# Eight cores, attention with sampled keys and a mixture of experts: the experts' biases as one product of the transposed gates per batch element, added by GpSimd, instead of one product in each of eight jobs

## The chip, the cores and the metric

The kernel runs on the 8 cores of one Trainium2 chip. Each core has 8 batch elements of its own, and the cores exchange nothing. The metric is the device time of the slowest core in microseconds, as the median of several runs.

## The reference, cut to what matters

An attention block with sampled positions comes first (not touched by the change). Its output goes through a layernorm and into eight experts, of which the two with the highest weights count for each row:

```python
x = x + attention(layernorm(x), ctx)             # x: 64 x 256 x 256
n = layernorm(x)
w = softmax(n @ W_router.T + b_router)           # 8 experts
gate = w where w is among the two largest of its row, else 0
out = x + sum over e of gate[e] * (n @ W_experts[e].T + b_experts[e])
```

The sum of the biases is a small product by itself: `gate` (256 x 8) times `b_experts` (8 x 256).

## The kernel before

Every engine has its own list of instructions and waits on semaphores. The lists are merged from the stages of all eight batch elements by a table, `PLAN`, with differences for single elements in `DIFFER`: each stage of element n stands at the moment 20 n + its number, and each engine's block walks through all moments and issues what is due (`due(stage, s)`). Stages of up to four or five elements are thus interleaved: while element n is in its experts, n + 2 and n + 3 are in their attention. Nothing but this table sets the order.

The attention makes most of the instructions: `spread_out` and `bound` (TensorE, VectorE) or `fetch`, `relu`, `cap` (SyncE's DMA queue, ScalarE) make interpolation matrices, `gather` multiplies them with keys and values (`gather_ps`), `score`, `weights`, `times_v`, `add_values` (GpSimd), `fold` and `project` finish it.

The experts of one element are eight jobs, j = 0 to 7: the row half t = j % 2 and the pair of experts c = j // 2. A job (`expert`) makes a 128 x 512 product for two experts in one PSUM bank. It begins with the biases: `pick[:, c, :]`, a table of ones and zeros, times `be_rows`, 96 rows of bfloat16 in which the eight biases stand in three parts (`setup_biases` splits them once at the start, on VectorE). Six products of `mx_hi`, `mx_lo` with `we_hi`, `we_lo` follow (`expert`, L1743). The jobs 2 and 3 are read out by ScalarE with the gate as scale (`weigh_job`, L1033) into `part`, which GpSimd adds to the output tile `stream` (`add_parts`, L861); the other six by VectorE, which accumulates in `acc` (L1368), added by `add_experts` (GpSimd, L867), after which the element is stored. Elements 0 to 4 use two banks, `expert_ps`; 5 to 7 have those of `spread_ps` as well. Ahead of the jobs stand the transposes (L1706), the copy `mx_t_out` (ScalarE, L1014), the router (L1715), the split into `mx_hi` and `mx_lo` (L1298, L1020, L829), and on VectorE some fifteen small instructions to the `gate` (L1356).

At the start, the first `queries` (L1695) need `wq_lo` (L1412), and VectorE makes it behind the first positions and behind `setup_biases` (L1432 to L1440).

Of the kernel before, what the change touches and what calls it, by code (L numbers as in the profile page):

```python
# [24 lines left out]
ALU = mybir.AluOpType  # L25
# [59 lines left out]
def constants():  # L85
# [39 lines left out]
    pick = np.zeros((BIAS_ROWS, NE // EJ, P), np.float32)  # L125
    for n in range(NE // EJ):
        pick[[n, 32 + n, 64 + n], n, :] = 1
# [14 lines left out]
def rows(dram, n):  # L142
# [6 lines left out]
    "norm_stats": -63, "norm": -72.75, "norm_apply": -64, "x_transpose": -58, "xn_t_out": -49.75, "xn_split": -52,  # L149
    "xn_upper": -45, "xn_lower": -64, "offsets": -43, "position_start": -42, "position_turns": -38.25,  # L150
    "position_modulo": -38.25, "position_below": -54, "position_wrap": -37.5, "position": -39, "position_hi": -35.75,
    "position_rest": -34.25, "position_mid": -35, "position_low": -31, "context": -40.25, "context_out": -40.75,
    "keys_values": (-37.25, -36), "differences": -33.5, "queries": (-34.75, -34.25), "queries_out": (-33.75, -31.75),
    "spread": (-27, -26, -24.5, -21, -15.25, -12, -8, -5), "bound": (-26.25, -25, -21, -18, -12, -9.75, -4.75, -3.25),
    "fetch": (-35, -33, -30, -28.25, -24, -22.75, -20.75, -20.5, -17.5, -17.25, -16.5, -14),
    "relu": (-30, -28.5, -24.5, -23, -21.25, -18.75, -18.25, -17.25, -12.5, -12.25, -11, -8.25),
    "cap": (-28.75, -22.75, -20, -19, -19, -18.25, -18, -16.75, -12.5, -10.25, -6.25, -3.75),
    "gather": (-24.75, -24, -18.75, -16.25, -16.25, -11.75, -11.75, -6.5, -5, -0.25), "gather_out": (-18, -8.75, -2.25),
    "times_q": (-4.25, 4.25, 5.5), "load": -40, "store_ix": -37.5, "positions": -29.5, "head_weights": 21.5,
    "load_stream": 34.25, "store": 112.25, "score": (2.75, 3.25, 3.75, 4.25), "soft_top": 4.25, "soft_less": 5.25,  # L160
    "exponentials": 5.5, "soft_total": 10.75, "soft_inverse": 11, "soft_weights": 13.25, "prob_hi": 15.5,
    "prob_rest": 19.25, "prob_mid": 17.25, "prob_low": 22,
    "weights": (25.5, 26.75, 29.25, 30.75, 33.75, 36.75, 39.5, 40, 41.5, 42),
    "times_v": (25.25, 27.5, 29, 30, 35.25, 37.25, 39.5, 40.75, 43.5, 44.25),
    "add_values": (28.5, 30.25, 32, 36.5, 39, 41.25, 44.75, 45.75), "fold": 51.5, "project": (48, 51.75),
    "residual": 44, "finish": 52, "moe_stats": 52.75, "moe_moments": 54.25, "moe_norm": 57.25, "moe_apply": 57.25,
    "moe_transpose": 61.25, "mx_t_out": 64.75, "mx_split": 63.25, "mx_upper": 82.5, "mx_lower": 64, "router": 81.25,
    "logits_add": 67, "logits_max": 69, "logits_less": 70, "moe_exponentials": 70.5, "moe_total": 70.75,
    "moe_inverse": 71.75, "moe_weights": 74.25, "best": 74.75, "chosen": 75, "others": 75.75, "gate": 76.25,
    "expert": (69, 72, 83, 83.75, 85.25, 85.5, 86.25, 91),  # L170
    "weigh_job": (78.5, 78.5, 82.25, 83.25, 86.5, 87.25, 88.75, 91.5), "add_parts": (83.75, 85), "add_experts": 85.5,
    "key_out": (-24.25, -21.25, -12.75, -11.25, -9, -1.75, 0.25),
# [4 lines left out]
        "setup_spread": (-50, -48.25, -45.75, -39.5, -39.5, -39.5, -37.5, -35.25, -30.75, -18.25), "load_first": -58.75,  # L177
        "load_router": -59.25, "load_experts": (-60, -57.75, -43, -38), "load_tables": -19, "setup_parts": -39.25,
        "setup_keep": -59.75, "setup_positions": -57.5, "setup_positions_out": -60, "setup_queries": -48.25,
        "setup_queries_hi": -46.25, "setup_differences": -52, "setup_biases": -51.25,  # L180
        "setup_experts": (-46.25, -39.75, -39, -14.25), "setup_experts_hi": (-42.5, -32.75, -24, -14),
        "setup_experts_lo": (-48.5, -43, -21.75, -17), "norm_stats": -58.25, "norm": -58, "norm_apply": -58,
        "x_transpose": -58.75, "xn_t_out": -60, "xn_split": -53.5, "xn_upper": -56.25, "xn_lower": -53.25,
        "offsets": -57.5, "position_start": -57, "position_turns": -54.25, "position_modulo": -54,
        "position_wrap": -53.25, "position": -47.75, "position_hi": -46.75, "position_rest": -51.5,
        "position_mid": -46.75, "position_low": -51.25, "context": -55.25, "context_out": -59.75,
        "keys_values": (-54.25, -51.75), "differences": -51.75, "queries": (-51, -45.25), "queries_out": (-42.5, -39),
        "spread": (-43.25, -37, -34.25, -30.25, -28.75, -26.5, -24.75, -21.75, -19.75, -17.75),
        "bound": (-42, -39.25, -36.5, -26.75, -26.25, -25.75, -23.5, -19, -18.25, -17),
        "fetch": (-54, -45.25, -42.25, -42.25, -39.75, -38.25, -34.25, -34.25, -30, -29.75),  # L190
        "relu": (-40.5, -36, -32.5, -30, -28.5, -24, -22.25, -19.5, -17.25, -17.25),
        "cap": (-35, -31.5, -31.5, -29.75, -25.75, -22, -20.75, -19, -17, -15.25),
        "gather": (-35.5, -34, -29, -27.5, -26, -24.75, -21.5, -19, -17.75, -13.25),
        "gather_out": (-25.75, -17.5, -14.5), "times_q": (-44, -27.5, -25.5), "store_ix": -58.75, "positions": -47.25,
        "head_weights": -5.5, "load_stream": -3.5, "store": 61, "score": (-11.75, -11.75, -11.75, -11.5),
        "soft_top": -9.75, "soft_less": -9.75, "exponentials": -10, "soft_total": -7.25, "soft_inverse": -6.75,
        "soft_weights": -5.5, "prob_hi": -7.75, "prob_rest": -5.25, "prob_mid": -6.75, "prob_low": -3.5,
        "weights": (-3, -0.5, 3.5, 5, 7.25, 8.75, 11, 15, 15.75, 17),
        "times_v": (-0.75, 2.25, 4.25, 5.5, 7.25, 11, 11.25, 14, 14.75, 16.5),
        "add_values": (-10, -5.5, 0, 3.5, 3.75, 5.5, 8.75, 17.75), "fold": 19, "project": (22.25, 22.5),  # L200
        "residual": -11.25, "finish": 24.25, "moe_stats": 25, "moe_moments": 25.25, "moe_norm": 22.25,
        "moe_apply": 26.75, "moe_transpose": 27.25, "mx_t_out": 27.75, "mx_split": 29.75, "mx_upper": 33,
        "mx_lower": 36.75, "router": 28.75, "logits_add": 30.75, "logits_max": 31.75, "logits_less": 32.5,
# [194 lines left out]
def gathers(b):  # L398

    return b.n + 3 < B  # L400


def program(nc, ins, out_d):
    (x, ctx, mask_t, wq_il, wq, woff, bq_il, bq_col, boff_col, wkv, bkv, wo, bo, wr, br, we, be, cons_d, setup_d, spread_d,
     weigh_d, pick_d) = ins
    with ExitStack() as es:
# [1459 lines left out]
```

## Time and profile before

| | |
|---|---|
| median of 3 runs | 405.87 us (404.49 to 406.4) |
| the profiled execution, its own time | 405.87 us |
| its span on the slowest core (core 5) | 404.3 us; the eight cores 396.8 to 404.3 us |
| TensorE busy | 347.4 us (86%) |
| VectorE busy | 329.9 us (82%) |
| ScalarE busy | 276.4 us (68%) |
| GpSimd busy | 203.7 us (50%) |

The span is the time from the core's first to its last instruction; 1.6 us of the execution lie around it. The duration that the profile gives one matmul holds the time in which the next one already streams behind it. What a matmul costs its engine is read from the distance of the starts.

### The profile page before, as it was taken

Reading aid. Unit: us, or ns where it says so; the run is one execution under the profiler, and the core shown is the slowest. Engines: PE = TensorE matmul, PEld = TensorE weight load, DVE = VectorE, ACT = ScalarE, POOL = GpSimd, SP = SyncE. Lnnn points to the kernel's source line nnn. Section 1 sums busy time; section 2 is a strip of 40 time slices with the busy share of each in tenths; the row PEclk is TensorE's granted clock in tenths of the full one; section 3 lists DMA queues with packets and bytes.
Section 4 is the critical chain, followed back from the end, with each engine's and each line's share of the span. In section 5 each row is a group of like instructions: output and inputs, shape, how many; then the busy total and the mean of one; then the engine's idle time right before and its main releaser. Section 6 shows DMA issues by size and latency. Waiting matters only on the chain.

```text
span 404.3 us, 10290 instructions; the slowest of 8 cores (396.8 to 404.3 us)
## 1 busy us (share of the span) xinstructions
PE 347.4 (86%) x3054; PEld 222.0 (55%) x3054; DVE 329.9 (82%) x728; ACT 276.4 (68%) x384; POOL 203.7 (50%) x191
## 2 busy tenths in 40 slices
PE   2436978988888899999999999999989997989794
PEld 2215335544445566665566556656755664756563
DVE  2268889989899899899999969889988787898553
ACT  0117899999699879787969769988999961211110
POOL 2013066425735576295735825791477645648313
PEclk9985899999999999999999999999999998999979
DMA  5446869468556944648566656756666600110000
GB/s 166 137 147 156 320 203 310 155 231 233 185 156 184 240 183 120 212 137 223 167 163 238 199 150 215 221 138 223 196 203 221 205 12 2 38 28 27 1 28 27
DMA packets 29502, 64.69 MB, mean 160 GB/s; under 512 B 6918, under 2 KB 15910, under 8 KB 29448
## 3 DMA queue, kind: packets, MB, share of 16 engines
q1 hardware_dynamic: 28634, 64.01, 51.1%
q8 instruction: 26, 0.43, 0.4%
q14 instruction: 28, 0.23, 0.2%
q10 hardware_dynamic: 814, 0.02, 0.1%
HBM read 60.16 MB, written 2.49 MB: 155 GB/s over the span
## 4 chain that ended last, share of the span: by engine, by line
PE 54%; issue 15%; DVE 14%; ACT 6%; DMA 5%; POOL 3%; ACTq 1%; DVEq 1%; SPq 0%; POOLq 0%
PE expert_ps L1743 14%; PE gather_ps L1581 11%; PE spread_ps L1562 3%; DVE prod_v L1249 3%; PE misc L1636 3%; PE spread_ps L1743 3%; PE misc L1603 3%; PE misc L1679 3%; PE misc L1622 3%; PE expert_ps L1738 3%; PE misc L1695 2%; DMA clip_r<-units_ix 2%; DMA boff_sb<-in_boff_col 2%; DVE gathered L1195 2%; ACT clip_r L921 2%
## 5 line engine op out<-in xcount | busy, mean ns | idle before, releaser
L921 ACT ACTIVATE clip_r<-clip_r,cons 128x1024 f32<-128x1024 f32 x96 | 108.6, 1149 | 4.3 <-DMA clip_r<-units_ix 4.2
L927 ACT ACTIVATE clip_r<-clip_r 128x1024 f32<-128x1024 f32 x96 | 100.1, 1056 | 0.9
L847 POOL TENSOR_TENSOR sum_v<-sum_v,prod_v 128x512 f32<-128x512 f32 x56 | 73.1, 1315 | 32.2 <-DVE prod_v L1249 31.9
L1099 DVE TENSOR_SCALAR clip_d<-spread_ps 128x1024 f32<-128x1024 f32 x64 | 77.9, 1218 | 6.6 <-PE spread_ps L1562 6.4
L1581 PE MATMUL gather_ps<-clip_r,dkv 128*32 128x256 f32 x768 | 57.8, 390 | 5.2 <-ACT clip_r L927 3.7
L839 POOL TENSOR_TENSOR gathered<-gathered,q_x 128x512 f32<-128x512 f32 x24 | 30.8, 1288 | 55.5 <-ACT gathered L938 48.3
L1743 PE MATMUL expert_ps<-we_hi,mx_lo 128*128 128x512 f32 x104 | 52.1, 501 | 0.0
L1562 PE MATMUL spread_ps<-pos,spread 128*128 128x256 bf16 x256 | 39.8, 279 | 8.9 <-DVE clip_d L1099 8.4
L1249 DVE TENSOR_TENSOR prod_v<-misc,gathered 128x512 f32<-128x512 f32 x56 | 38.3, 683 | 7.6 <-PE misc L1603 6.8
L1743 PE MATMUL expert_ps<-we_hi,mx_hi 128*128 128x512 f32 x104 | 42.0, 404 | 0.0
L1743 PE MATMUL expert_ps<-we_lo,mx_hi 128*128 128x512 f32 x104 | 42.0, 404 | 0.0
L1195 DVE TENSOR_TENSOR gathered<-gather_ps,q_x 128x512 f32<-128x512 f32 x56 | 38.1, 680 | 4.1 <-PE gather_ps L1581 3.9
L1368 DVE SCALAR_TENSOR_TENSOR acc<-expert_ps,gate,acc 128x256 f32<-128x256 f32 x68 | 32.6, 481 | 10.4 <-PE expert_ps L1743 5.5
L1581 PE MATMUL gather_ps<-clip_d,dkv 128*32 128x256 f32 x512 | 40.4, 383 | 0.0
L1562 PEld LDWEIGHTS spread_ps<-pos,spread 128*128 128x128 bf16 x256 | 22.2, 100 | 27.8 <-issue 24.7
L1581 PEld LDWEIGHTS gather_ps<-clip_r,dkv 128*32 128x32 f32 x768 | 18.5, 108 | 28.5 <-issue 24.4
L1603 PE MATMUL misc<-pr_part,weigh 128*128 128x256 bf16 x140 | 27.3, 276 | 5.0 <-DVE prod_v L1249 4.0
L861 POOL TENSOR_TENSOR stream<-stream,part 128x512 f32<-128x512 f32 x16 | 20.8, 1302 | 17.1 <-ACT part L1033 16.2
L1581 PEld LDWEIGHTS gather_ps<-clip_d,dkv 128*32 128x32 f32 x512 | 17.7, 111 | 10.5 <-issue 0.8
L1603 PEld LDWEIGHTS misc<-pr_part,weigh 128*128 128x128 bf16 x140 | 9.3, 98 | 24.8 <-issue 24.1
L1743 PEld LDWEIGHTS expert_ps<-we_hi,mx_hi 128*128 128x128 f32 x104 | 20.1, 193 | 4.8
L1743 PEld LDWEIGHTS expert_ps<-we_hi,mx_lo 128*128 128x128 f32 x104 | 20.4, 196 | 3.8 <-issue 0.7
(148 smaller groups left out, 661.7 us busy)
## 6 DMA issues: line engine op xcount, KB each, us to landing
clip_r<-units_ix SPq DMA_DIRECT2D x96, 512.0 KB, 5.0
x_sb<-in_x SPq DMA_DIRECT2D x8, 256.0 KB, 5.8
gathered<-in_we SPq DMA_DIRECT2D x4, 512.0 KB, 9.0
stream<-in_x SPq DMA_DIRECT2D x8, 256.0 KB, 4.8
out<-stream SPq DMA_DIRECT2D x8, 256.0 KB, 3.3
ctx_sb<-in_ctx SPq DMA_DIRECT2D x8, 120.0 KB, 5.5
pr_part<-pr_parts SPq DMA_DIRECT2D x24, 40.0 KB, 1.9
wkv_sb<-in_wkv SPq DMA_DIRECT2D x1, 512.0 KB, 7.4
```

What stands on the lines that cost most here:

```text
L839: nc.gpsimd.tensor_tensor(both, both, keyed(b, m), ALU.mult).then_inc(prod_k_done, 1)
L847: nc.gpsimd.tensor_tensor(s, s, prod_v[:, (m - HP) % VB, :], ALU.add).then_inc(sum_v_done[m % HP], 1)
L921: nc.scalar.activation(clip_of(b, u), clip_of(b, u), ACT.Relu, bias=rowc(R_RAMP), scale=-1.0).then_inc(relu_done, 1)
L927: nc.scalar.activation(clip_of(b, u), clip_of(b, u), ACT.Relu, bias=1.0, scale=-1.0).then_inc(cap_done, 1)
L1099: nc.vector.tensor_scalar(clip_of(b, u), spread_ps[:, :], 0.0, 1.0, ALU.max, ALU.min).then_inc(bound_done, 1)
L1195: nc.vector.tensor_tensor(flat(gathered[b.par][:, 2 * m:2 * m + 2, :]), gather_ps[m % 2][:, :], flat(keyed(b, m)), ALU.mult).then_inc(keye ...
L1249: nc.vector.tensor_tensor(into, weights_ps(b, m), flat(gathered[b.par][:, 2 * m:2 * m + 2, :]), ALU.mult).then_inc(prod_v_done, 1)
L1368: nc.vector.scalar_tensor_tensor(acc[:, t, :], product, gate[:, t, e:e + 1], acc[:, t, :], ALU.mult, ALU.add).then_inc(expert_done, 1)
L1562: mm = nc.tensor.matmul(spread_ps[:, j * Q:(j + 1) * Q], spread[:, GH * ROW_UNITS.index(u) + j, :], pos[b.par][:, :], start=True, stop=True)
L1581: mm = nc.tensor.matmul(gather_ps[u // 2 % 2][32 * j:32 * j + 32, u % 2 * Q:(u % 2 + 1) * Q], dkv[b.par][:, 32 * h:32 * h + 32], clip_of(b ...
L1603: mm = nc.tensor.matmul(weights_ps(b, m)[:, u % 2 * Q:(u % 2 + 1) * Q], weigh[:, u % HG, :], pr_part[:, :, u // HG, :], start=True, stop=True)
L1743: mm = nc.tensor.matmul(job_ps(b, j), xs[:, d, t * P:(t + 1) * P], ws[:, d, EJ * c * OUT_D:EJ * (c + 1) * OUT_D], start=False, stop=(n == ...
```

## The change: one product of the gates per element

The first product of each job is gone, and the six others begin the accumulation. In its place, for each element: VectorE splits the gates into an upper part, twice, and a rest (`gate_split`, two instructions); TensorE transposes them to 96 x 128 (`gate_turn`), ScalarE copies that to SBUF (`gate_out`), TensorE multiplies it with the bias rows, now 96 x 512 for both row halves (`gate_bias`), ScalarE copies the 128 x 512 result to `bias` (`bias_out`), and GpSimd adds it to `stream` (`add_bias`) ahead of `add_experts`. The products use the bank `expert_ps1` for elements 0 to 4, so that job 1 of the next element waits for `bias_out`, and `gather_ps0` for 5 to 7. `setup_biases` has three instructions instead of five. The biases come by six small DMAs of 8 rows instead of one of 96, behind one that clears `gate_parts` instead of loading `pick`.

```diff
@@ loads
-        moe_loads = [(flat(pick[:, :, :]), pick_d.bitcast(BF16)), (be_sb, be)]
+        moe_loads = [(flat(gate_parts[:, :, :]).bitcast(BF16), pick_d.bitcast(BF16))]
+        for first in (0, 32, 64):
+            for t in range(QT):
+                moe_loads.append((be_sb[first + NE * t:first + NE * (t + 1), t * OUT_D:(t + 1) * OUT_D],
+                                  bass.AP(be.tensor, 0, [[OUT_D, NE], [1, OUT_D]])))
@@ GpSimd
+            def add_bias(b):
+                pool.wait_ge(bias_done, b.n + 1)
+                pool.wait_ge(parts_added, EJ * (b.n + 1))
+                s = flat(stream[b.n % XB][:, :, :])
+                nc.gpsimd.tensor_tensor(s, s, flat(bias[:, :, :]), ALU.add).then_inc(bias_added, 1)
@@ ScalarE
+            def gate_out(b):
+                act.wait_ge(turn_full, b.n + 1)
+                if b.has(1):
+                    act.wait_ge(bias_full, b.n)
+                nc.scalar.copy(gate_t[:, :], bias_bank(b)[0:BIAS_ROWS, 0:P]).then_inc(turn_done, 1)
+            def bias_out(b):
+                act.wait_ge(bias_full, b.n + 1)
+                if b.has(1):
+                    act.wait_ge(bias_added, b.n)
+                nc.scalar.copy(flat(bias[:, :, :]), bias_bank(b)).then_inc(bias_done, 1)
@@ VectorE
+            def gate_split(b):
+                dve.wait_ge(gate_done, b.n + 1)
...
+                nc.vector.tensor_scalar(gate_parts[:, 0:2, 0:QT * NE].bitcast(U32), both.broadcast_to([P, 2, QT * NE]).bitcast(U32),
+                                        UPPER, None, ALU.bitwise_and).then_inc(gate_split_done, 1)
+                dve.wait_ge(gate_split_done, 2 * b.n + 1)
+                nc.vector.tensor_tensor(gate_parts[:, 2:3, 0:QT * NE], both, gate_parts[:, 0:1, 0:QT * NE], ALU.subtract
+                                        ).then_inc(gate_split_done, 1)
@@ TensorE
+            def gate_turn(b):
+                pe.wait_ge(gate_split_done, 2 * (b.n + 1))
...
+                nc.tensor.transpose(bias_bank(b)[0:BIAS_ROWS, 0:P], flat(gate_parts[:, :, :]), ident).then_inc(turn_full, 1)
+            def gate_bias(b):
+                pe.wait_ge(turn_done, b.n + 1)
...
+                nc.tensor.matmul(bias_bank(b), gate_t[:, :], be_rows[:, :], start=True, stop=True).then_inc(bias_full, 1)
             def expert(b, j):
+                if j == 1 and b.has(1):
+                    pe.wait_ge(bias_done, min(b.n, sum(gathers(Batch(n)) for n in range(B))))
...
-                nc.tensor.matmul(job_ps(b, j), pick[:, c, :], be_rows[:, :], start=True, stop=False)
@@ the order: every stage of every element has a new moment, such as
-        "differences": -51.75, "queries": (-51, -45.25), "queries_out": (-42.5, -39),
```

All numbers of `PLAN` and `DIFFER` are new, so that the lists differ in many places. Two of them carry steps of the prediction.

The first is TensorE's list from the transposes of the last element on (`misc`, `expert_ps`, `spread_ps`, `gather_ps` are PSUM tiles). Before:

```order
L1706 MATMUL expert_ps<-cons,part 128x128 x4
L1715 MATMUL expert_ps<-wr_sb,mx_t 128x8 x4
L1738 MATMUL expert_ps<-be_rows,pick 128x512
L1743 MATMUL expert_ps<-we_hi,mx_lo 128x512
L1743 MATMUL expert_ps<-we_lo,mx_hi 128x512
L1743 MATMUL expert_ps<-we_hi,mx_hi 128x512
L1743 MATMUL expert_ps<-we_hi,mx_lo 128x512
L1743 MATMUL expert_ps<-we_lo,mx_hi 128x512
L1743 MATMUL expert_ps<-we_hi,mx_hi 128x512
L1738 MATMUL expert_ps<-be_rows,pick 128x512
```

And now:

```order
L1757 MATMUL expert_ps<-cons,part 128x128 x4
L1777 MATMUL gather_ps<-cons,gate_parts 96x128
L1766 MATMUL expert_ps<-wr_sb,mx_t 128x8 x4
L1783 MATMUL gather_ps<-be_rows,gate_t 128x512
L1809 MATMUL expert_ps<-we_hi,mx_lo 128x512
L1809 MATMUL expert_ps<-we_lo,mx_hi 128x512
L1809 MATMUL expert_ps<-we_hi,mx_hi 128x512
L1809 MATMUL expert_ps<-we_hi,mx_lo 128x512
L1809 MATMUL expert_ps<-we_lo,mx_hi 128x512
L1809 MATMUL expert_ps<-we_hi,mx_hi 128x512
```

The bias product ahead of each six is gone. The turn and the product of the gates that stand here (L1777, L1783) belong to element 6; those of element 7 stand behind its jobs 4 and 5.

The second is VectorE's list at the start, from the last but one of the first positions' instructions on. Before:

```order
L1131 TENSOR_SCALAR upper<-xn_t 128x512
L1164 SCALAR_TENSOR_TENSOR z<-below,lens,rest 80x256
L1425 TENSOR_SCALAR dbias<-dbias,cons 128x512
L1181 TENSOR_TENSOR dkv<-misc,dbias 128x512
L1169 SCALAR_TENSOR_TENSOR rest<-ix_parts,cons,below 80x256
L1432 CAST be_rows<-gathered 96x512
L1434 SCALAR_TENSOR_TENSOR gathered<-be_rows,cons,gathered 96x512
L1438 CAST be_rows<-gathered 32x512 x2
L1440 SCALAR_TENSOR_TENSOR be_rows<-be_rows,cons,gathered 32x512
L1174 SCALAR_TENSOR_TENSOR ix_parts<-ix_parts,cons,rest 80x256
L1418 TENSOR_TENSOR spread<-marks 128x512
L1404 TENSOR_SCALAR room<-room 128x512
```

And now:

```order
L1205 SCALAR_TENSOR_TENSOR z<-below,lens,rest 80x256
L1485 TENSOR_SCALAR gathered<-gathered 96x512
L1487 CAST be_rows<-gathered 96x512
L1489 TENSOR_TENSOR be_rows<-gathered 32x512
L1210 SCALAR_TENSOR_TENSOR rest<-ix_parts,cons,below 80x256
L1459 TENSOR_SCALAR room<-room 128x512
L1464 TENSOR_SCALAR bq_x_sb<-bq_il_sb,cons 128x1 x4
L1467 TENSOR_TENSOR wq_lo<-room 128x512
L1473 TENSOR_TENSOR spread<-marks 128x512
L1215 SCALAR_TENSOR_TENSOR ix_parts<-ix_parts,cons,rest 80x256
L1172 TENSOR_SCALAR upper<-xn_t 128x512
L1145 BN_STATS stats<-x_sb 128x6 x2
```

The biases' split is shorter and `wq_lo` (now L1467) stands ahead of `dkv`, `spread` and the low part of the positions; `upper`, from which the queries' other operands come, has moved behind it.

## Rows read from the trace of the kernel before

**Rows 1.** The page: busy time, share of the span, instructions of each engine.

```profile
PE 347.4 (86%) x3054; PEld 222.0 (55%) x3054; DVE 329.9 (82%) x728; ACT 276.4 (68%) x384; POOL 203.7 (50%) x191
```

**Rows 2.** Stretches: length, busy PE, PEld, DVE, ACT, POOL (instructions), granted clock, DMA share, GB/s.

```profile
150.00:300.00 150.00, 144.55 (x1320) 95.06 (x1323) 134.39 (x286) 127.03 (x178) 85.79 (x75) 1.00 0.61 187
300.00:340.00 40.00, 37.53 (x394) 23.77 (x390) 32.43 (x73) 28.89 (x39) 25.73 (x23) 0.96 0.38 126
340.00:380.00 40.00, 36.52 (x188) 25.89 (x180) 32.70 (x93) 5.58 (x14) 23.48 (x20) 1.00 0.08 24
380.00:404.30 24.30, 16.93 (x65) 11.86 (x64) 11.76 (x35) 3.11 (x7) 6.37 (x5) 0.83 0.06 23
```

**Rows 3.** The chain that ended last: shares of the span by engine.

```profile
PE 54%; issue 15%; DVE 14%; ACT 6%; DMA 5%; POOL 3%; ACTq 1%; DVEq 1%; SPq 0%; POOLq 0%
```

**Rows 4.** The bias products (L1738) alone, in stretches: busy PE, PEld (instructions).

```profile
150.00:300.00 150.00, 10.72 (x28) 2.72 (x28) 1.00 0.61 187
340.00:380.00 40.00, 6.16 (x16) 1.56 (x16) 1.00 0.08 24
380.00:404.30 24.30, 3.59 (x8) 0.84 (x8) 0.83 0.06 23
```

**Rows 5.** TensorE in order of time, one job: start, duration, what.

```profile
270.27 0.38 PE L1738 MATMUL expert_ps<-be_rows,pick 96*128 96x512 bf16 x1
...
270.72 0.40 PE L1743 MATMUL expert_ps<-we_lo,mx_hi 128*128 128x512 f32 x1
270.95 0.40 PE L1743 MATMUL expert_ps<-we_hi,mx_hi 128*128 128x512 f32 x1
```

**Rows 6.** The last element in order of time, its first and last jobs.

```profile
380.97 1.03 PE L1715 MATMUL expert_ps<-wr_sb,mx_t 128*128 128x8 f32 x8 [0.93 <-ACT mx_t L1014]
383.25 0.58 PE L1738 MATMUL expert_ps<-be_rows,pick 96*128 96x512 bf16 x1 [1.25 <-POOL mx_lo L829]
...
384.06 0.63 PE L1743 MATMUL expert_ps<-we_lo,mx_hi 128*128 128x512 f32 x1
...
398.71 0.40 PE L1743 MATMUL spread_ps<-we_hi,mx_hi 128*128 128x512 f32 x1
```

**Rows 7.** The same element's last steps on GpSimd.

```profile
393.80 2.71 POOL L861 TENSOR_TENSOR stream<-stream,part 128x512 f32<-128x512 f32 x2 [6.36 <-ACT part L1033]
400.50 1.26 POOL L867 TENSOR_TENSOR stream<-stream,acc 128x512 f32<-128x512 f32 x1 [3.99 <-DVE acc L1368]
```

**Rows 8.** The start in order of time.

```profile
21.14 0.47 DVE L1164 SCALAR_TENSOR_TENSOR z<-below,lens,rest 80x256 f32<-80x256 f32 x1
21.37 1.77 POOL L822 TENSOR_TENSOR xn_lo<-xn_t,upper 128x512 fp32r<-128x512 f32 x1 [13.72 <-DVE upper L1131]
26.14 0.75 DVE L1434 SCALAR_TENSOR_TENSOR gathered<-be_rows,cons,gathered 96x512 f32<-96x512 bf16 x1
30.95 0.68 DVE L1412 TENSOR_TENSOR wq_lo<-room 128x512 fp32r<-128x512 f32 x1
31.77 0.55 PE L1695 MATMUL misc<-xn_hi,wq_lo 128*128 128x256 f32 x1 [7.66 <-DVE wq_lo L1412]
```

**Rows 9.** Groups of instructions: count, busy us, mean ns, idle before.

```profile
L938 ACT COPY gathered<-gather_ps 128x512 f32<-128x512 f32 x24 | 13.9, 579 | 4.0 <-PE gather_ps L1581 2.3 <-DVE prod_v L1249 1.7
L1038 ACT COPY wpos<-misc 128x160 f32<-128x160 f32 x1 | 0.3, 276 | 0.0
L1343 DVE COPY chosen<-best 128x4 f32<-128x4 f32 x8 | 4.3, 541 | 0.4
L1356 DVE TENSOR_TENSOR gate<-weight,others 128x16 f32<-128x16 f32 x8 | 1.9, 242 | 0.7 <-DVE others L1349 0.7
L1706 PE MATMUL expert_ps<-cons,part 128*128 128x128 f32 x32 | 4.9, 275 | 0.1
L921 ACT ACTIVATE clip_r<-clip_r,cons 128x1024 f32<-128x1024 f32 x96 | 108.6, 1149 | 4.3 <-DMA clip_r<-units_ix 4.2
```

**Rows 10.** Single groups' durations: shortest, median, longest ns.

```profile
L1131 DVE TENSOR_SCALAR upper<-xn_t x8: 415/423/1735, 20.8 to 262.6; 128x512 uint32<-128x512 uint32 x8
```

More of the change, by code:

```diff
@@ L154 @@
[L154 to L169, printed above, removed]
@@ L187 @@
[L187 to L192, printed above, removed]
@@ new lines @@
+        "keys_values": (-55.5, -54.5), "differences": -52, "queries": (-51.75, -51), "queries_out": (-50, -47.75),
+        "spread": (-49, -41.75, -40, -34.5, -30.25, -25.25, -24.5, -23.5, -19.25, -18.75),
+        "bound": (-47, -36, -33.25, -29.75, -25, -24.25, -22.5, -21.75, -20.75, -17.25),
+        "fetch": (-52.25, -47.25, -46.25, -42.25, -41.75, -40.5, -39, -37.5, -33.75, -31),
+        "relu": (-47, -43.25, -38, -35.25, -26.25, -22.75, -22.25, -20.75, -19.75, -15.25),
+        "cap": (-43.25, -38, -32.5, -32, -24, -22, -19.75, -19, -18.5, -13.75),
@@ new lines @@
+        "logits_add": 32.5, "logits_max": 33.5, "logits_less": 34.25, "moe_exponentials": 33.25, "moe_total": 36.5,
+        "moe_inverse": 38, "moe_weights": 38, "best": 38.75, "chosen": 40.75, "others": 44, "gate": 44.5,
+        "gate_split": 48, "gate_turn": 63.25, "gate_out": 57.75, "gate_bias": 65.5, "bias_out": 65.5,
+        "expert": (38.5, 38.75, 39.5, 41, 43, 48.25, 53.25, 55.5),
+        "weigh_job": (46, 46.25, 41.25, 43.75, 50.75, 58.25, 59.5, 61.75), "add_parts": (53.75, 67), "add_experts": 80,
@@ new lines @@
+        "queries": (-23, -22), "queries_out": (-27.25, -27),
+        "spread": (-24, -18.5, -13.75, -8.5, -3.75, -0.25, 2.25, 5.5),
+        "bound": (-19.5, -17.25, -15.5, -8.75, -3.75, 1, 4.75, 6.75),
+        "fetch": (-26.25, -22.25, -22.25, -19.5, -19, -17, -13.75, -8, -6.25, -5.75, 0, 12),
+        "relu": (-28.5, -28.25, -26.75, -17, -17, -13, -12.5, -8.5, -8.25, 0, 1.75, 3.25),
+        "cap": (-28, -24.25, -23, -17, -10.5, -8.75, -5.5, -4.5, -1.25, 0.5, 2.75, 3.25),
+        "gather": (-20, -13.75, -11.25, -7, -5.5, 1.5, 2, 6.5, 10, 11.25), "gather_out": (-11, 1.25, 4.75),
@@ L430, in program @@
         weigh = sb("weigh", [P, HG, P], BF16)
-        pick = sb("pick", [BIAS_ROWS, NE // EJ, P], BF16)
+        gate_parts = sb("gate_parts", [P, 3, 32])
+        gate_t = sb("gate_t", [BIAS_ROWS, P], F32R)
+        bias = sb("bias", [P, QT, OUT_D])
         wq_hi = sb("wq_hi", [P, DC, HP * P], F32R)
@@ L1783, in _ @@
                     router(b)
+                for b, _ in due("gate_turn", s):
+                    gate_turn(b)
+                for b, _ in due("gate_bias", s):
+                    gate_bias(b)
                 for b, j in due("expert", s):
```

442 lines of the change are left out of this document (235 added, 207 removed).

## The prediction

> **What bounds the kernel now.** I begin with the busy shares of the page [rows 1]: TensorE 86%, VectorE 82%, ScalarE 68%, GpSimd 50%. Averages over stages with different limits prove nothing, so the second view is the busy time by stretches [rows 2]. From 150 to 300 us TensorE is busy 144.55 of 150 us, VectorE 134.39, ScalarE 127.03, GpSimd 85.79. From 340 to 380 ScalarE is nearly idle, TensorE has 36.52 of 40 us and VectorE 32.70. The reader is to see one engine without room and one close behind it. The third view is the chain that ended last [rows 3]: TensorE holds 54% of the span, VectorE 14%, ScalarE 6%, DMA 5%, GpSimd 3%; 15% is issue time, in which no wait shows. Of the 82% that have an owner, TensorE has 54/82, two thirds. Work taken from TensorE should thus shorten the span, but not one for one.
>
> The fourth view is the bias products alone [rows 4]: 28 of the 64 lie in 150 to 300 us, 16 in 340 to 380, 8 in the last 24.3; the other 12 lie between 130 and 150 and between 300 and 340. None lies ahead of 130 us: the first third of the kernel can win nothing from their removal.
>
> **What a removed product costs.** Its row says 0.38 us, but the engine's time is the distance of the starts. From the bias product at 270.27 to the third start of that job at 270.72 are two distances, 0.225 each, and the next start follows at 270.95 [rows 5]: 0.23 us. In the first two jobs of the last element the same two distances take 384.06 - 383.25 = 0.81 us, 0.40 each [rows 6]; the granted clock of that stretch is 0.83 [rows 2], and these two jobs run at the lower of the two levels.
>
> **What is added on TensorE, per element:** one transpose and one product. The product is as wide as the removed ones, 0.23. A transpose lasts 0.275 us [rows 9]; by the ratio of 0.23 to the 0.40 that a product lasts, its distance is 0.16 (between 0, where TensorE waits anyway, and 0.275). Together 0.39 per element, against 8 x 0.23 = 1.84.
>
> **The sum, stage by stage.**
>
> The start. The first queries begin at 31.77, after 7.66 us of waiting for `wq_lo`, which VectorE makes from 30.95 [rows 8]. From the end of the first `z` at about 21.6, I lay out VectorE's new list with the durations of these rows: three bias instructions instead of five (about 0.4, 0.4 and 0.7 with gaps, end 23.3; before, the split with its 0.75 us instruction at 26.14 ended near 28.7), the rest of the positions, and `wq_lo` ends near 25.7. But `upper` now comes behind `spread` and the low part: it ends near 27.3, `xn_lo` on GpSimd takes 1.77 more, and `dkv` is ready near 29.3. So what is late next is `xn_lo` and `dkv`, and the queries start near 29.4 instead of 31.77: **-2.4 us**. Bounds: 0, if VectorE stands waiting for the six small bias loads, which leave SyncE about 3 us later than the one before, or if the stage behind it is held by ScalarE; -2.9, if only `xn_lo` counted. The clearing of the bias rows falls into VectorE's first idle time.
>
> 130 to 340 us. 40 products leave: -9.2. Five elements' additions come: +1.95. Net -7.25 of TensorE's time.
>
> 340 to 380 us. 16 products leave: -3.7. Element 5 adds 0.39. The turn and the product of element 6 now stand around the router of element 7, where TensorE waits 0.93 and 1.25 us in any case [rows 6]; they cost nothing as long as the copy between them is done in that gap. Net -3.3.
>
> These two make 10.5 us; TensorE's share of the owned chain, two thirds, makes it **-6.9**. Against that stand the added instructions on other engines in the same stretches, seven elements of them, each charged with its engine's share of the owned chain:
> - VectorE: the split in two instructions. I take the small copy `chosen` (mean 0.54) and `gate` (0.24) [rows 9] as their neighbours: 7 x 0.78 = 5.5, times 14/82: +0.9.
> - ScalarE: a copy of 128 columns (0.28) and one of 512 (0.58) [rows 9]: 7 x 0.86 = 6.0, times 6/82: +0.4.
> - GpSimd: one more addition, 1.3 us as its others [rows 7]. It has half its time free [rows 1]; +0.
> - TensorE stands between turn and product where the list has little between them: a transpose's 0.275 and a copy's 0.28 make 0.55. In element 5 nothing stands between, in element 4 one pair of products of 0.23: +0.5 and +0.3 rounded, **+0.8**.
>
> That leaves 6.9 - 0.9 - 0.4 - 0.8 = **-4.8**.
>
> The last element. From 383.25 to 398.71 the jobs follow each other without a wait, and behind them stand only the last two accumulations and one addition of 1.26 us [rows 6, 7]. Eight products leave, two at 0.40 and six at 0.23: -2.2, and 0.39 comes: **-1.8**. The new addition waits for nothing late: the two parts' additions end at 396.5 [rows 7], one more of 1.3 ends at 397.8, ahead of the 400.50 at which the last one starts. Both ends move forward by about the same.
>
> Sum: 2.4 + 4.8 + 1.8 = 9.0 us. The profiled execution took 405.87, which is the median too. **Prediction 396.9 us.**
>
> **A rule against this change.** One `upper` took 1.735 us where its median is 0.423 [rows 10]: 1.31 longer, which is the time of one GpSimd addition. The same shows in the mean of 0.54 for `chosen`, a copy of four columns. The Trainium skill (SBUF — State Buffer, "SBUF: two separate sides") says that VectorE in a two-port mode, or with two SBUF inputs, and GpSimd exclude each other for a whole instruction. The trace agrees, by the 1.735. By that rule both new VectorE instructions can be held, and the new GpSimd addition can hold others.
>
> **The rivals.**
>
> *All of TensorE's time comes back.* The 15% of issue time may be TensorE's as well, and the other engines may have room. 2.4 + 10.5 + 1.8 = 14.7: 391.2 us. For it: 96% busy from 150 to 300. Against it: VectorE at 90% in the same stretch.
>
> *VectorE becomes the bound.* From 150 to 300, 28 products are 3.5 elements. TensorE would need 144.55 - 3.5 x (1.84 - 0.39) = 139.5. VectorE, if every new split is held for one GpSimd addition and every new addition holds one VectorE instruction, needs 134.39 + 3.5 x (0.78 + 1.3 + 1.3) = 146.2, and the stretch gets longer by some 1.7; for seven elements +3.4, against -4.2 at the ends: 405.1. With a quarter of the holds, VectorE needs 139.4 and only then is level with TensorE. Between them, at half, it stands near 402, which I take as its time.
>
> *The hand-overs through ScalarE hold TensorE: slower.* Turn and product are separated by a ScalarE copy, and job 1 of the next element waits for another one. ScalarE's list holds clips of 1.15 us each [rows 9] and is 85% busy from 150 to 300. If each of the ten crossings of elements 0 to 4 waits for one clip with TensorE standing, this costs 11.5, and 9.0 becomes a loss of 2.5: 408.4. It decides from a mean wait of 0.9 us per crossing. For it: in-order lists. Against it: between turn and product of elements 0 to 3 stand up to a dozen other products, which cover a clip.
>
> *Nothing is won.* The new order of all the other stages may open new waits of its own in the first 130 us, where nothing is saved, and eat the gain: near 405.9.
>
> **How the numbers follow.** The forecast 47%, all time back 20%, VectorE 17%, ScalarE's hand-overs 10%, nothing 6%. About 0.5%, 2 us, is what a measurement of this kernel can tell from no change. The forecast, the full return and nearly all of the VectorE case are faster: 0.82. Nothing, and the rest of the VectorE case: 0.07. Slower 0.11. The range reaches from a little below the full return, 389.5, to 403.5, behind the middle of the VectorE case; its neighbours outside are the hand-overs, no gain and the worst holds, about 2 in 10. The forecast's own range is 395 to 401: a half to four fifths of the 10.5, less the 2.1 of charges, with the start between its bounds.
>
> **What would show it.** Right: 48 TensorE instructions fewer; the first queries near 29.4; TensorE's busy time in the middle down, its share still above 93%; jobs of the last element 1.4 us apart where they were 1.6, and the stretch from its first to its last product shorter by 1.8; the copies to `gate_t` and `bias` with hardly a waiter. Wrong: queries that wait for `dkv`, `xn_lo` or the bias loads to 31 us or more; splits of over 1 us; waits of TensorE for the `gate_t` copy or for `bias`; VectorE above 95% in the middle; a new gap of TensorE ahead of 130 us. The prediction fails low if the new order also fills TensorE's old gaps, which I counted at nothing: 150 to 300 alone has 5.4 us of them, and the stretch ahead of 130 more.

## The result, and the profile after

The changed kernel took 390.34 us (median of 4, 390.03 to 395.42), the kernel before, beside it, 406.13 (404.49 to 410.93): ratio 0.9654, 95% interval 0.9552 to 0.9755. In two further comparisons it gave 0.9591 (0.9542 to 0.9639; 393.60 against 410.36 us) and 0.9626 (0.9577 to 0.9675; 391.69 against 407.71). It is faster by 3.5 to 4.1%, 14 to 17 us, where 9.0 were forecast. In some executions the cores of one die show a lower granted clock and take longer; the ratios and the means over cores below leave those executions out.

The page, busy time of each engine, of the changed kernel (span 388.4 us on its slowest core, beside [rows 1]), and the chain that ended last (beside [rows 3]):

```profile
PE 334.9 (86%) x3006; PEld 216.5 (56%) x3006; DVE 330.8 (85%) x743; ACT 280.6 (72%) x400; POOL 213.6 (55%) x199
...
PE 48%; DVE 19%; issue 14%; DMA 7%; ACT 6%; POOL 2%; ACTq 1%; DVEq 1%; SPq 1%; POOLq 0%
```

48 TensorE instructions fewer, and 12.5 us less of its busy time. VectorE and ScalarE have nearly the same work in a shorter span, so their shares rise; GpSimd has 9.9 us more, its eight new additions.

The stretches (columns as in [rows 2]):

```profile
150.00:300.00 150.00, 142.89 (x1393) 93.50 (x1393) 133.86 (x309) 134.84 (x188) 94.64 (x83) 0.99 0.69 196
300.00:340.00 40.00, 37.35 (x299) 24.90 (x298) 34.64 (x79) 19.35 (x32) 26.51 (x22) 1.00 0.25 68
340.00:380.00 40.00, 34.66 (x152) 25.94 (x150) 31.44 (x92) 7.85 (x19) 22.32 (x21) 0.91 0.04 15
```

TensorE is at 95% from 150 to 300 us, where it was at 96%. The point is in the counts: 1393 TensorE instructions fit into this stretch, 1320 before; VectorE 309, before 286. More of the kernel passes in the same time, at the same busy share.

The start, in order of time (beside [rows 8]); `z` and the queries are the ends to compare:

```profile
12.01 0.15 DVE L1441 TENSOR_TENSOR bpos<-misc,boff_sb 80x1 f32<-80x1 f32 x1 [2.65 <-DMA boff_sb<-in_boff_col]
...
18.43 0.48 DVE L1205 SCALAR_TENSOR_TENSOR z<-below,lens,rest 80x256 f32<-80x256 f32 x1
...
19.36 0.42 DVE L1487 CAST be_rows<-gathered 96x512 fp32r<-96x512 f32 x1
19.89 0.68 DVE L1489 TENSOR_TENSOR be_rows<-gathered 32x512 fp32r<-32x512 f32 x1
...
22.21 0.68 DVE L1467 TENSOR_TENSOR wq_lo<-room 128x512 fp32r<-128x512 f32 x1
24.37 1.27 POOL L839 TENSOR_TENSOR xn_lo<-xn_t,upper 128x512 fp32r<-128x512 f32 x1 [15.84 <-DVE upper L1172]
25.35 0.66 DVE L1222 TENSOR_TENSOR dkv<-misc,dbias 128x512 f32<-128x512 f32 x1
26.26 0.55 PE L1746 MATMUL misc<-xn_hi,wq_lo 128*128 128x256 f32 x1 [1.88 <-DVE dkv L1222]
```

`xn_lo` and `dkv` are late last, as forecast. But the queries start at 26.26, not 29.4: `z` itself ended 2.7 us earlier on this core. What came earlier is `boff_sb`, the offsets of the positions. The same instruction in the kernel before:

```profile
14.57 0.15 DVE L1386 TENSOR_TENSOR bpos<-misc,boff_sb 80x1 f32<-80x1 f32 x1 [6.08 <-DMA boff_sb<-in_boff_col]
```

The last element (beside [rows 6]), from the router to its last product, and its last steps on GpSimd (beside [rows 7]):

```profile
367.27 0.29 PE L1777 MATMUL gather_ps<-cons,gate_parts 128*96 128x128 f32 x1 [0.61 <-DVE gate_parts L1410]
367.59 1.03 PE L1766 MATMUL expert_ps<-wr_sb,mx_t 128*128 128x8 f32 x8
369.32 0.47 PE L1783 MATMUL gather_ps<-be_rows,gate_t 96*128 96x512 f32 x1 [0.70 <-ACT gate_t L1065]
369.87 0.47 PE L1809 MATMUL expert_ps<-we_hi,mx_lo 128*128 128x512 f32 x1
...
374.28 0.39 PE L1809 MATMUL spread_ps<-we_hi,mx_lo 128*128 128x512 f32 x1
...
375.68 0.40 PE L1809 MATMUL spread_ps<-we_hi,mx_lo 128*128 128x512 f32 x1
...
382.81 0.39 PE L1809 MATMUL spread_ps<-we_hi,mx_hi 128*128 128x512 f32 x1
```

```profile
378.44 2.72 POOL L878 TENSOR_TENSOR stream<-stream,part 128x512 f32<-128x512 f32 x2 [4.95 <-ACT part L1058]
381.33 1.29 POOL L884 TENSOR_TENSOR stream<-stream,bias 128x512 f32<-128x512 f32 x1 [0.17 <-POOL stream L878]
384.59 1.26 POOL L890 TENSOR_TENSOR stream<-stream,acc 128x512 f32<-128x512 f32 x1 [1.96 <-DVE acc L1423]
```

Router to first product takes 2.28 us, the same as before (380.97 to 383.25): element 6's turn and product lie in that gap. Jobs are 1.40 us apart at the upper clock level (374.28, 375.68). First to last start: 12.94 us, before 15.46. The new addition ends 1.97 us ahead of the last one's start.

The new instructions and who waits for them (groups: busy us, mean ns; waits: us, times, longest):

```profile
L1783 PE MATMUL expert_ps<-be_rows,gate_t 96*128 96x512 f32 x5 | 2.4, 480 | 0.5 <-ACT gate_t L1065 0.3 <-issue 0.2
L1410 DVE TENSOR_TENSOR gate_parts<-gate,gate_parts 128x16 f32<-128x16 f32 x8 | 2.4, 294 | 0.8
L1407 DVE TENSOR_SCALAR gate_parts<-gate 128x32 uint32<-128x32 uint32 x8 | 1.6, 204 | 0.0
L1783 PE MATMUL gather_ps<-be_rows,gate_t 96*128 96x512 f32 x3 | 1.3, 446 | 1.3 <-ACT gate_t L1065 1.3
```

```profile
POOL stream L884 <- ACT bias L1071: 11.7, 6, 5.9
ACT gate_t L1065 <- PE gather_ps L1777: 5.0, 2, 4.4
```

TensorE stands 1.6 us in all for the `gate_t` copy and not at all for `bias`; GpSimd stands for `bias`, which costs nothing there. A split takes 0.50 us (0.20 + 0.29), not 0.78. Both parts are means that hold one long case; here it is, and what GpSimd did at that time:

```profile
296.90 0.44 DVE L1407 TENSOR_SCALAR gate_parts<-gate 128x32 uint32<-128x32 uint32 x1
297.44 1.12 DVE L1410 TENSOR_TENSOR gate_parts<-gate,gate_parts 128x16 f32<-128x16 f32 x1
```

```profile
296.01 1.29 POOL L890 TENSOR_TENSOR stream<-stream,acc 128x512 f32<-128x512 f32 x1 [0.20 <-POOL stream L884]
297.26 1.27 POOL L864 TENSOR_TENSOR sum_v<-sum_v,prod_v 128x512 f32<-128x512 f32 x1
```

The long second instruction starts just behind a GpSimd addition and ends with it (298.56 and 298.53).

**Where the time went, by milestones.** For each profile I took on all eight cores the start of the first queries and the first and last expert product, and TensorE's busy time between these two; the table gives means over the cores, in us.

```
kernel                       queries  first   last    first to last: length  TensorE busy  idle   span
before                          30.3  137.5  394.9                    257.4         243.4  14.0  400.7
changed (three profiles)        25.8  131.8  381.0                    249.2         234.0  15.2  386.9
new order alone, first          28.7  135.7  392.0                    256.2         241.6  14.7  397.9
new order alone, again          28.7  135.4  388.4                    253.0         240.3  12.7  394.2
old order, no bias products     29.9  138.4  393.8                    255.4         234.4  21.0  399.7
new order, no bias path         26.2  133.0  377.0                    244.0         229.3  14.7  382.9
```

The gain is 5.7 us ahead of the first expert product and 8.2 behind it. The timed figures go by the slowest core, and the cores also lie closer together: over the executions of the second comparison the slowest core is 6.2 us above the mean of the cores before (408.7, 402.5) and 4.5 after (392.1, 387.6).

### The profile page after: what moved, and what is told of

Same layout as the page of the kernel before. It is cut to its first block, busy times and chain, and to the rows that moved or that the text cites. A ratio compares the mean times of both kernels' runs of the same rounds, so it can differ in the third digit from the quotient of the medians.

```text
span 388.4 us, 10349 instructions; the slowest of 8 cores (384.4 to 388.4 us)
## 1 busy us (share of the span) xinstructions
PE 334.9 (86%) x3006; PEld 216.5 (56%) x3006; DVE 330.8 (85%) x743; ACT 280.6 (72%) x400; POOL 213.6 (55%) x199
## 4 chain that ended last, share of the span: by engine, by line
PE 48%; DVE 19%; issue 14%; DMA 7%; ACT 6%; POOL 2%; ACTq 1%; DVEq 1%; SPq 1%; POOLq 0%
PE expert_ps L1809 13%; PE gather_ps L1632 11%; DVE clip_d L1140 4%; PE misc L1673 4%; PE spread_ps L1613 4%; PE misc L1687 3%; PE misc L1654 3%; DVE prod_v L1290 3%; DMA gathered<-in_we 3%; DMA clip_r<-units_ix 3%; PE spread_ps L1809 2%; PE misc L1730 2%; PE misc L1723 2%; ACT q_x L1015 2%; PE misc L1746 2%
## 5 line engine op out<-in xcount | busy, mean ns | idle before, releaser
L1809 PE MATMUL expert_ps<-we_hi,mx_lo 128*128 128x512 f32 x104 | 46.6, 448 | 1.7 <-DVE logits L1349 0.8
L856 POOL TENSOR_TENSOR gathered<-gathered,q_x 128x512 f32<-128x512 f32 x24 | 32.0, 1337 | 28.3 <-ACT gathered L963 28.3
L1613 PE MATMUL spread_ps<-pos,spread 128*128 128x256 bf16 x256 | 39.0, 274 | 7.6 <-DVE clip_d L1140 7.2
L1632 PEld LDWEIGHTS gather_ps<-clip_r,dkv 128*32 128x32 f32 x768 | 18.7, 108 | 30.0 <-issue 25.4
L1673 PE MATMUL misc<-gathered,cons 128*32 128x160 f32 x512 | 22.3, 312 | 0.2
```

Source lines behind the costliest of these rows:

```text
L1613: mm = nc.tensor.matmul(spread_ps[:, j * Q:(j + 1) * Q], spread[:, GH * ROW_UNITS.index(u) + j, :], pos[b.par][:, :], start=True, stop=True)
L1632: mm = nc.tensor.matmul(gather_ps[u // 2 % 2][32 * j:32 * j + 32, u % 2 * Q:(u % 2 + 1) * Q], dkv[b.par][:, 32 * h:32 * h + 32], clip_of(b ...
L1673: mm = nc.tensor.matmul(misc[1][32 * g:32 * g + 32, 0:NK * QR], score_w[:, g % 2, r, :], gathered[b.par][:, :, r * QR:(r + 1) * QR].rearra ...
L1809: mm = nc.tensor.matmul(job_ps(b, j), xs[:, d, t * P:(t + 1) * P], ws[:, d, EJ * c * OUT_D:EJ * (c + 1) * OUT_D], start=(n == 1), stop=(n ...
```

## The experiments

**Theory A:** the new order of all the other stages makes more than half of the gain. **Theory B,** the prediction's: the bias products' TensorE time makes it, and the order of the rest is worth only what the start shows. I name kernels by what they hold. The letters in the recorded expectations do not all follow these two: in those of the order alone (the first time) and of the new way under the old order, A is the removed work and B is the new order.

**1. The new order alone.** The code of before with the changed kernel's table of moments:

```
-PLAN = {"norm_stats": -63, "norm": -72.75, ...      (the table of before)
+PLAN = {"norm_stats": -75.5, "norm": -80.75, ...    (the table of after)
```

> The old bias products, eight per element, under the new order of all stages. Theory A (the removed work on TensorE and the shorter start make the gain, the order as such nothing): within 2 us of the kernel before less what the reordered start gives, 402 to 405 us, and TensorE busy 345 us or more. Theory B (the new order makes most of it): 394 to 398 us.

Measured 401.06 us, ratio 0.9778 (0.9704 to 0.9852). The kernel before took 410.27 beside it, above the 406 from which the expectation's times were worked out, so the ratio decides: it lies in the band for the new order (394 to 398 us are 0.970 to 0.980), not in the other (402 to 405, 0.990 to 0.997). And once more, beside the changed kernel:

> The kernel before with the changed kernel's order of stages, a second time (first ratio 0.978). Theory A (the order made more than half of the gain): 0.975 to 0.981 again, so 3 to 6 us above the changed kernel. Theory B (the new order only serves the removed products): above 0.99.

Measured 400.04 us, 0.9741 (0.9700 to 0.9782). The order alone brings 9 to 10 us of the timed figure. Theory B falls: the order is worth far more than what the start shows.

**2. The changed kernel beside it.**

> The changed kernel itself, beside the next three on one chip, so that their differences are read there. Both theories: ratio 0.965, within 0.955 to 0.975 (390.3 against 406.1 us measured first).

Measured 393.60 us, 0.9591. So the new way of adding biases is worth 6.4 us on top of the order (400.04 - 393.60; by the ratios 0.0150, within about 0.006). That includes the shorter setup. "More than half" holds for the timed figure, which goes by the slowest core: 10.3 of 16.8 us. In the mean over the cores of the same executions (402.5 before, 394.8 with the order alone, 387.6 changed) the order brings 7.7 us and the new code 7.2, so there the two are about equal.

**3. The new way under the old order.** The changed kernel's code with the table of before; the moments of its new stages, and of the additions and stores behind them, I placed by hand.

```
+MORE = {0: {'gate_split': 42.75, 'gate_turn': 68.25, 'gate_out': 68.25, 'gate_bias': 69.25, 'bias_out': 69.25, ...
```

> The new bias path, one turn and one product per element, in the order of the kernel before (all other stages at their old moments; the new stages at places like those of the changed kernel, the additions to the output somewhat later). Theory A: 392 to 395 us, nearly the whole gain. Theory B: 397 to 401 us, about what my working gave without the reordered start. If the hand-overs through ScalarE hold TensorE in an order that was not made for them: waits of TensorE for gate_t, and less gain.

Measured 441.68 us, ratio 1.0756 (1.0667 to 1.0844): 31 us slower than before, where every case of the expectation was a gain: all of it missed. Its waits (us, times, longest):

```profile
POOL stream L880 <- ACT bias L1067: 39.6, 7, 9.4
...
DVE prod_v L1286 <- PE misc L1650: 24.1, 15, 6.3
...
PE expert_ps L1779 <- ACT gate_t L1061: 8.0, 2, 4.1
```

GpSimd, in order, stands 39.6 us for `bias` with the next elements' work behind it; the changed kernel's GpSimd stands 11.7. TensorE stands up to 4.1 us between turn and product. This is the rival of the hand-overs; by the sizes of these waits the queue behind GpSimd is the larger part, which no run separates. It shows what a bad place costs, not what the best place in the old order would: the places are mine.

**4. What the bias products cost, in either order.** The kernel before without them, and the changed kernel without its bias path; both leave the biases out of the output.

```
-                nc.tensor.matmul(job_ps(b, j), pick[:, c, :], be_rows[:, :], start=True, stop=False)
...
-                                              ws[:, d, EJ * c * OUT_D:EJ * (c + 1) * OUT_D], start=False, stop=(n == 3 * DC))
+                                              ws[:, d, EJ * c * OUT_D:EJ * (c + 1) * OUT_D], start=(n == 1), stop=(n == 3 * DC))
```

> The kernel before without the eight bias products an element, in its own order; the biases are missing from the output. 14.7 us of TensorE time leave and nothing comes. By my prediction's two thirds: 9.8 us, ratio 0.976. At half: 7.4 us, ratio 0.982. If the old order holds the time where it is (each engine waits at the places the order fixed): 0.99 to 1.00, and the new order is what turns the freed time into a shorter run.

Measured 405.71 us, 0.9863 (0.9815 to 0.9911): 4.7 us by the medians, 5.6 by the ratio, of 14.7 (3.6 to 7.6 by the interval, so the prediction's two thirds, 9.8, lie outside). It falls between the cases that were expected, a held time and one half. The page of this kernel and its stretch from 150 to 300 us:

```profile
PE 339.9 (84%) x2990; PEld 217.3 (54%) x2990; DVE 328.1 (81%) x728; ACT 275.9 (68%) x384; POOL 203.7 (50%) x191
...
150.00:300.00 150.00, 139.39 (x1272) 90.15 (x1270) 130.06 (x284) 124.62 (x175) 84.57 (x74) 0.99 0.72 188
```

TensorE, busy 144.55 us of this stretch before [rows 2], is now busy 139.39, and VectorE fell too (134.39 to 130.06). Between first and last expert product its busy time fell by 9.0 us and its idle time rose by 7.0, from 14.0 to 21.0, in the table above: most of what left became idle time.

```
-                for b, _ in due("gate_turn", s):
-                    gate_turn(b)
...                                       (the same for the split, product, two copies and the addition)
```

> The changed kernel without its bias path: no split, turn, product, two copies and addition an element, so the sum of gate times bias is missing from the output. Against the changed kernel it saves 8 x 0.39 = 3.1 us of TensorE and 8 x 0.78 us of VectorE. By the charges of my prediction (turn and product 8 x 0.39 x 2/3 = 2.1, VectorE split 0.9, ScalarE 0.4, TensorE standing 0.8): 4 us less, ratio 0.955. Theory A, with TensorE time worth half and the waits as short as the changed kernel's trace shows them: 2 to 3 us less, ratio 0.958 to 0.960. If the path were free: 0.965. Against the order alone with the eight products it shows what 14.7 us of TensorE time are worth in the new order: 7 us at half (ratio 0.018 lower), 10 us at two thirds (0.024).

Measured 389.16 us, 0.9475 (0.9433 to 0.9517). Against the order alone with its eight products that is 10.9 us less, but this kernel also has the changed one's shorter setup: its first expert product comes at 133.0, against 135.4 beside it. Between first and last expert product, where the products are, it needs 244.0 us against 253.0: 9.0 of 14.7, 61%, and TensorE's idle time grows by 2.0 only. One profile of each is a thin base, as the two profiles of the order alone differ by 3.2 us in this length. But the mean over the cores of six executions agrees: 394.8 and 383.3 us, 11.5 less, of which 2.4 are the start's, leaves 9.1. The same mean in the old order is 402.5 and 398.2, 4.3 us or 29%. Against the changed kernel it is 4.4 us shorter by the medians, 4.8 by the ratio: the price of the whole new path.

**5. TensorE time added.** The changed kernel with one overwritten product at the head of each of the 64 jobs:

```
+                nc.tensor.matmul(job_ps(b, j), mx_lo[:, 0, t * P:(t + 1) * P],
+                                 we_hi[:, 0, EJ * c * OUT_D:EJ * (c + 1) * OUT_D], start=True, stop=True)
```

> The changed kernel with one more 128 x 512 product at the head of each job, overwritten by the job's own first product, so that the result is unchanged: 64 products of 0.23 us, 14.7 us of TensorE's time, and nothing else. If TensorE's time is the kernel's time: plus 13 to 15 us, 403 to 405. If two thirds of it count, as I had reckoned: plus 9 to 10, 399 to 400. If VectorE has become the bound in the middle: plus 7 or less.

Measured 403.56 us, ratio 0.9825 (0.9758 to 0.9893). The changed kernel did not run beside it; against the mean of its three ratios, 0.9624, that is 0.020, 8.2 us of 14.7, 56%, give or take some 3 us. It lies between the expectation's cases, 9 to 10 at two thirds and 7 or less with VectorE as the bound.

**6. The start.** The kernel before with its setup's bias split issued behind the queries' operands:

```
-"setup_biases": -51.25,
+"setup_biases": -43.75,
```

> The kernel before with one number changed: the biases' split at the start stands 7.5 moments later in VectorE's list, behind the making of the queries' weights. The first queries should start 3 us earlier, near 28.7 instead of 31.8, and TensorE's granted clock from 30 to 40 us should not fall to 0.50. If a start won is kept to the end: minus 2.5 to 4 us, 401.5 to 403.5. If ScalarE, which is the busiest engine from 40 to 100 us, sets the pace there: minus 0 to 1.

Measured 410.82 us, 1.0028 (0.9981 to 1.0074). The queries start at 27.0 (mean of the cores) instead of 30.3, and the first expert product at 138.9 instead of 137.5. So an earlier start of the queries was worth nothing here. The split that stood ahead of them now stands behind them on VectorE, which is the likely reason; no run shows it by itself.

Then the changed kernel once more with both directions beside it:

> The changed kernel once more, beside the next three on one chip: ratio 0.959 to 0.965, as in its two runs before. The next three are read against it.

Measured 391.69 us, 0.9626.

```
+                for k in range(6):
+                    spare = sum_v[0:BIAS_ROWS, k, :] if k < 2 else prod_v[0:BIAS_ROWS, k - 2, :]
+                    nc.vector.tensor_copy(spare, be_rest)
```

> The changed kernel with six more copies of the bias rows into tiles not yet in use, in the middle of the setup's bias split, ahead of the first queries on VectorE: 2.5 us of VectorE time at 19 us. First queries 2.5 us later (28.3 instead of 25.7, mean of cores). Prediction's start term (a start moved by x moves the end by x): 2.5 us more, ratio 0.006 above. Theory from the kernel before with its setup split moved (queries 3.3 us earlier, end unmoved): nothing, and the first expert job stays near 132.

Measured 392.50 us, 0.9630 (0.9583 to 0.9676). Queries at 28.2 (25.9 without), first expert product at 134.5 (131.8), last at 382.7 (380.5); the mean core of six executions is 1.2 us longer, the median time 0.8. The delay reaches the expert products in full, and 0.8 to 2.2 us of 2.5 the end.

```
-"setup_biases": -56.25,
+"setup_biases": -43.75,
```

> The changed kernel with its setup's bias split issued later (position -43.75 instead of -56.25, a number only), behind the queries' operands on VectorE. First queries up to 1.7 us earlier. Start term of the prediction: 1.7 us less, ratio 0.004 lower. By the same move in the kernel before (no change): 0.000, or up to 1 us more, because the split then stands among the first ramp pieces.

Measured 392.44 us, 0.9646 (0.9592 to 0.9700). Queries at 25.4, first expert product at 133.6. Once more moving the split gains nothing. Neither difference in time is larger than what these runs can tell; the milestones are.

**7. VectorE time added.** The split five times, four of them into a spare tile:

```
+                for k in range(4):
+                    nc.vector.tensor_scalar(again[:, k, 0:2, 0:QT * NE].bitcast(U32), ..., UPPER, None, ALU.bitwise_and)
+                    nc.vector.tensor_tensor(again[:, k, 2:3, 0:QT * NE], both, gate_parts[:, 0:1, 0:QT * NE], ALU.subtract)
```

> The changed kernel with its gate split issued five times on VectorE, the last four into a spare tile nobody reads, so nothing waits for them but what stands behind them on VectorE: 8 x 4 x 0.50 = 16 us of VectorE time more (0.20 + 0.29 us a split in the trace). By my prediction's charge (14/82 of added VectorE time): 2.7 us more, ratio 0.007 above the changed kernel. Rival of the prediction (VectorE is the bound of the middle): 13 to 16 us more, ratio 0.032 to 0.04 above. If VectorE's idle time takes all of it: nothing.

Ratio 0.9816 (0.9745 to 0.9888), from three executions of 398.00 to 401.93 us. That is 0.0190 above the changed kernel, 7.7 us, with both intervals 4 to 11. What was added, by its groups:

```profile
L1416 DVE TENSOR_TENSOR again<-gate,gate_parts 128x16 f32<-128x16 f32 x32 | 7.6, 238 | 0.0
L1414 DVE TENSOR_SCALAR again<-gate 128x32 uint32<-128x32 uint32 x32 | 5.5, 176 | 0.0
```

13.1 us, so 0.6 us a microsecond (0.3 to 0.9). Both expectations miss: the prediction's charge of 14/82 gives 2.2, the full bound 13.1. At this place, work added to VectorE costs about what work added to TensorE does between the same two products. The work stands in eight blocks of some 1.6 us right behind each gate, ahead of the reading of that element's jobs, and whether the same time spread elsewhere would cost as much was not run. The profile has TensorE idle 21.6 us between them, 6.4 more than the changed kernel.

## Why the prediction came out as it did

**What bounds the kernel: right for TensorE, short for VectorE.** TensorE stays at 93% and more in the middle, and some 0.6 of its time comes back in the new order. But time added to VectorE behind the gates costs about as much.

**The price of a removed product, 0.23 us: right.** Jobs are 1.40 us apart where they were 1.6.

**Two thirds of TensorE's time comes back: nearly right in the new order (61% for products taken off, 56% for products put on), wrong in the old one (32 to 38%).** One factor for the kernel, read from the chain, was the wrong form: each in-order list fixes where freed time can go.

**The charges: the sum right, a term wrong.** The whole path was put at 2.1 (turn and product, 8 x 0.39 x 2/3) + 0.9 + 0.4 + 0.8 = 4.2 us and measures 4.4 to 4.8. The VectorE term was mis-sized: 4.0 us of splits at the measured 0.6 make 2.4, where 0.9 stood. TensorE's standing of 0.8 is 1.6 by the waits. The others must then be smaller than I had them, or overlap, which no run takes apart.

**The exclusion rule** (the Trainium skill, SBUF — State Buffer, "SBUF: two separate sides") was weighed as the force against this change. The page names VectorE with two SBUF inputs, which the second instruction of a split has. The changed kernel's groups, `upper` of the keys' and of the experts' operands apart (shortest, median, longest ns):

```profile
L1407 DVE TENSOR_SCALAR gate_parts<-gate x8: 166/171/441, 139.1 to 376.7; 128x32 uint32<-128x32 uint32 x8
L1410 DVE TENSOR_TENSOR gate_parts<-gate,gate_parts x8: 174/176/1121, 139.3 to 377.0; 128x16 f32<-128x16 f32 x8
L1172 DVE TENSOR_SCALAR upper<-xn_t x8: 416/422/750, 23.8 to 264.0; 128x512 uint32<-128x512 uint32 x8
```

One second instruction of eight took 1121 ns against a median of 176 and ended with the GpSimd addition beside it, so the trace agrees with the rule. On 22 of the 24 cores of the three profiles at least one split was held to over 1.1 us, in three of them to 1231 to 1245 ns, a whole addition (1.27). "Splits of over 1 us" was one of the prediction's signs of being wrong, and it came; but it comes about once in eight elements, where the rival's 402 needed half of all splits held. The `upper` of the keys was at most 0.75 us in this profile where one of 1735 ns stood [rows 10]. That one had waited for the 2.4 us of a setup instruction (`we_lo`, L872 before) and not, as the prediction read it, for an addition. The rule's rival, VectorE as the bound at 402, did not come, though the price of added VectorE time shows that this engine had little room.

**The start, -2.4: the right rows, the wrong end.** In the mean over the cores, from the start of the first `z` to the queries took 12.8 us before and takes 9.8 now; the new order alone makes it 11.6, the shorter split the other 1.8. From the end of the last `z` I had laid out 7.8 us (21.6 to 29.4); on the slowest core it took 7.35 (18.91 to 26.26). But what counts is the first expert product, 5.7 us earlier: 2.0 by the order alone (137.5 to 135.5), 3.7 with the new code. Of the 3.7, 1.8 are the split's and 1.5 an earlier `z` (17.2 to 15.7, mean of the cores); 0.4 have no owner. The earlier `z` I had not counted, and the likely cause is that the tables which the setup loads shrank. The loads of the kernel with the new order alone, and of the changed one (KB each, us to landing):

```profile
gathered<-in_be SPq DMA_DIRECT2D x1, 192.0 KB, 8.3
pick<-in_pick SPq DMA_DIRECT2D x1, 96.0 KB, 5.9
```

```profile
gathered<-in_be SPq DMA_DIRECT2D x6, 8.0 KB
gate_parts<-in_pick SPq DMA_DIRECT2D x1, 48.0 KB
```

288 KB became 96, and VectorE's wait for `boff_sb` fell from 6.1 us (5.4 with the new order alone) to 2.7 on the slowest cores, and from 4.4 (4.1) to 2.9 in the mean of all. That the bytes are the cause is read from these rows; no run changed them by themselves. I had put "VectorE stands waiting for the six small bias loads" as a risk, and did not ask what the fewer bytes free.

**The last element, -1.8: right, a little more.** First to last product is 2.5 us shorter, the gap behind the router unchanged, the new addition hidden.

**The step that failed: the new order of all other stages counted at nothing.** It is worth 9 to 10 us alone by the slowest core (7 to 8 in the mean over the cores), and the new code, the whole subject of the sum, 6.4 (7.2). I had priced the moved stages only where they touch the bias path and the start. The prediction named this itself as its way to fail low. Summed as measured in one comparison: 10.3 + 6.4 = 16.7. For the second I had 8.4 (4.8, 1.8, and of the start's 2.4 the 1.8 that the traces give to the shorter split), 2.0 too much, though it even includes the unforeseen tables; for the first the 0.6 left of the start. The forecast's own range, 395 to 401, missed. The wide range held the time only since it reached to the rival "all of TensorE's time comes back", 391.2; that is luck, for the number is that rival's and the mechanism is not: about 0.4 of that time does not come back even in the new order.

**Open.** Which of the moved stages bring the 10 us was not found. Nearly the whole table differs, and mixtures of the two tables, by stage, element or engine, were not run. By the milestones 2.0 us lie ahead of the first expert product and 1.2 to 4.4 behind it; the rest is in the distance between the mean and the slowest core.

## What to carry to other kernels

A change that comes with a new order is two changes: price the order as a term of its own, with a range that goes to the idle time of the engine that binds, and count what lies outside the edited lines. In a kernel of fixed in-order lists the worth of removed work depends on the order: the same 14.7 us of products gave some 5 in the old list and 9 in the new one. Ask of every table that shrinks which load behind it comes earlier, and move work from the start only if it does not land on the same engine a little later.

## What the runs showed that I had not expected

Two engines can bind together: between the first and last expert product, one microsecond of TensorE was worth 0.56 to 0.61 us of the end and one of VectorE, added behind the gates, 0.6 (0.3 to 0.9), though the chain gave them 54% and 14% of the span.

TensorE's granted clock differs in the start. From 30 to 50 us the kernel before has a granted clock of 0.50 and 0.78, the changed one, whose queries come 5.5 us earlier on these cores, 1.00 (columns: length, TensorE busy, granted clock, DMA share, GB/s; before first):

```profile
30.00:40.00 10.00, 6.57 (x28) 0.50 0.60 145
40.00:50.00 10.00, 9.53 (x68) 0.78 0.88 335
```

```profile
30.00:40.00 10.00, 6.03 (x43) 1.00 0.86 258
40.00:50.00 10.00, 6.92 (x82) 1.00 0.77 185
```

0.50 is the lower of its two levels, 1.2 GHz, and it followed 7.66 us in which TensorE stood [rows 8]; the changed kernel's wait there is 1.88. Not every core of the changed kernel keeps the upper level: core 4 has 0.74 from 30 to 40 us. The kernel before with its split moved, whose queries waited 5.09 us on its slowest core, has 0.87 there and gained nothing in time. What the clock of this stretch is worth at the end was not separated.
